# Layer norm ahead of the second attention: ScalarE instead of VectorE, another place for the moments, straight code instead of loops

## Chip, cores, metric

The kernel runs on one core of a Trainium2 chip. The metric is the device time of one execution in microseconds (us); the figure quoted for a kernel is the median of its runs. The engines are TensorE (PE; its weight loads are listed as PEld), VectorE (DVE), ScalarE (ACT), GpSimd (POOL) and SyncE (SP), which here issues most DMAs. Each engine works through its own queue in order; they meet at semaphores.

## The reference, cut to what matters

The input is 4 sequences of 1024 tokens with 128 features. Four blocks follow, each of the form `x = x + block(layernorm(x))`: a retention network, a mixture of experts with balanced routing, an attention, and a top-2 mixture of experts. The change concerns the third, ahead of its similarity matrix:

```python
n = (x - mean(x)) / sqrt(var(x) + 1e-5)         # per token
qk = silu(n @ wqk + bqk)
q = qk * gamma[0] + beta[0]
k = qk * gamma[1] + beta[1]
v = silu(n @ wv + bv)
attn = laplacian(q @ k.T / 1024 + rel_bias)     # causal, per sequence
x = x + attn @ v
```

## The kernel before, in words

The 4096 tokens are 32 tiles of 128 tokens (partitions) by 128 features, held in SBUF as `X`. They are worked on in `NG` = 8 groups of four tiles; group g uses buffer u = g % 2 of everything that has two. `add_moe(b)` (L1560) adds the expert results of sequence b (two groups, 1024 wide) to `X` once they are back from HBM.

For each group the stage does:

- moments (`ln_begin`, L467 and L472): DVE's statistics of the four tiles, a wait for them, and four aggregates, which give mean and variance in `mv`;
- root (`ln_root`, L477 and L479): POOL adds epsilon and raises to the power -0.5, which gives `rstd`;
- normalise (`ln_end`, L484): DVE subtracts the mean and multiplies by `rstd`, four instructions of 128x128, into `xn`;
- transposes (L789) of the four tiles on PE into one PSUM bank, and ACT's copy of it to `xT` (L1137);
- products with `wqk` (L867, two matmul records) and `wv` (L870) on PE, into PSUM;
- ACT's Silu of the first (L1144), with its bias; DVE's addition of the bias of v (L1572), and then ACT's Silu of v (L1146);
- two DVE instructions that make q and k of the Silu's result (L1576). They are the second half of `make_qk(g)`, whose first half is the addition at L1572.

The first similarity product (L888) waits for q, k and v of all groups. Ahead of ACT's first Silu its table is loaded (L1133), and behind the last the Gelu table (L1151).

The order is written out by hand for each engine. DVE's queue is, in a loop over h of two groups per pass: normalise(g+2), moments(g+3), make_qk(g), with the first and last groups written out around it, and `add_moe` 0 to 3 all ahead of the loop. ACT's queue for group g is `silus(g)`: copy(g+1), Silu of qk(g), Silu of v(g). PE's is transposes(g+1), wqk(g), wv(g). POOL's loop is root(g) for g = 0 to 7. The transposes wait on `ln_out`, which counts the groups normalised. In the first layer norms of the kernel (`root` at L1799 to L1805, `normalise` at L1034) the split between engines is another: POOL also makes mean times rstd and its negative, and ACT normalises with these as bias and scale per partition.

Of the kernel before, what the change touches and what calls it, by code (L numbers as in the profile page):

```python
# [20 lines left out]
ALU = mybir.AluOpType  # L21
ACT = mybir.ActivationFunctionType
AX = mybir.AxisListType

P = 128
# [4 lines left out]
NG = NT // 4  # L30
# [94 lines left out]
def after(n):  # L125

    return n + 1 + CREDIT


def mega_kernel(nc, w, out):  # L130
    with ExitStack() as ctx:
        def sb(name, shape, dt=F32):
            return ctx.enter_context(nc.sbuf_tensor(name, shape, dt))

        def sem(name):
            return ctx.enter_context(nc.semaphore(name))

        X = sb("X", [P, NT, P])
# [5 lines left out]
        zeros = sb("zeros", [P, P])  # L144

        vectors = sb("vectors", [P, sum(n for _, _, n in COLUMNS)])
        repeated = sb("repeated", [P, sum(n for _, _, n in REPEATED)])

        def packed(buf, table):
            views, c = [], 0  # L150
            for _, _, n in table:
                views.append(buf[:, c:c + n])
                c += n
            return views
# [72 lines left out]
        mv = sb("mv", [P, 2, 4, 2])  # L227
        veps = sb("veps", [P, 2, 4])
        rstd = sb("rstd", [P, 2, 4])
# [4 lines left out]
        norm_ve, norm_rs, norm_ms, norm_nb = [sb(name, [P, 2, 20]) for name in ("norm_ve", "norm_rs", "norm_ms", "norm_nb")]  # L234
        xn = sb("xn", [P, 3, 512])
# [82 lines left out]
        def YT(h, u):  # L318

            return R[:].rearrange("p (g t) d -> p g (t d)", t=4)[:, 2 * h + u, :]  # L320
# [3 lines left out]
        def counter(name, engine):  # L324
            s = sem(name)
            names.setdefault(engine, []).append(s)
            return s
# [8 lines left out]
        ln_rstd = counter("ln_rstd", "pool")  # L336
        ln_out = counter("ln_out", "dve")
# [24 lines left out]
        t4_ps = counter("t4_ps", "pe")  # L362
# [79 lines left out]
        block_out = [sem(f"block_out{k}") for k in range(4)]  # L442
        back = v_rep_in
        top_added = sem("top_added")
        gates_ok = sem("gates_ok")
        second_weighed = sem("second_weighed")

# [17 lines left out]
        def ln_begin(dve, tiles, k, u):  # L465
            for j, t in enumerate(tiles):
                last = nc.vector.bn_stats(stats[:, u, j, :], t)  # L467
            last.then_inc(ln_stats, 1)
            dve.wait_ge(ln_stats, after(k))
            dve.sem_inc(passed, 1)  # L470
            for j in range(len(tiles)):
                last = nc.vector.bn_aggr(mv[:, u, j, :], stats[:, u, j, :])  # L472
            last.then_inc(ln_moments, 1)

        def ln_root(pool, n, k, u):
            pool.wait_ge(ln_moments, after(k))
            nc.gpsimd.tensor_tensor(veps[:, u, 0:n], mv[:, u, 0:n, 1], eps4[:, 0:n], ALU.add).then_inc(ln_veps, 1)  # L477
            pool.wait_ge(ln_veps, after(k))
            nc.gpsimd.tensor_tensor(rstd[:, u, 0:n], veps[:, u, 0:n], mhalf[:, 0:n], ALU.pow).then_inc(ln_rstd, 1)  # L479

        def ln_end(dve, tiles, outs, k, u):
            dve.wait_ge(ln_rstd, after(k))
            for j, (t, o) in enumerate(zip(tiles, outs)):
                last = nc.vector.tensor_scalar(o, t, mv[:, u, j, 0:1], rstd[:, u, j:j + 1],  # L484
                                               ALU.subtract, ALU.mult)
            last.then_inc(ln_out, 1)

        def quarters(ap):
            return [ap[:, P * j:P * (j + 1)] for j in range(4)]


        LN_ATT = 0
# [42 lines left out]
        T4_ATT = 0  # L535
# [477 lines left out]
        def _(act):  # L1013
# [108 lines left out]
            for e in range(NE):  # L1122
                if e >= 2:
                    act.wait_ge(moe_y_ps, e - 1)
                for f in range(FF):
                    act.wait_ge(moe_h_ps, 4 * e + f + 1)
                    nc.scalar.activation(hid[:, e % 2, f, :], ps_h[f][:, :], ACT.Gelu_apprx_tanh,
                                         bias=moe_b1[:, e, f:f + 1]).then_inc(moe_h_sb, 1)
# [6 lines left out]
            def copy_att(G, u):  # L1135
                act.wait_ge(t4_ps, after(G))
                nc.scalar.activation(xT[:, u, :], ps_t4[:, :], ACT.Copy).then_inc(t4_sb, 1)  # L1137
            def silus(g):
                u = g % 2
                if g + 1 < NG:  # L1140
                    copy_att(T4_ATT + g + 1, 1 - u)
                act.wait_ge(qk_ps, after(g))
                act.wait_ge(qk_ready, after(g - 2))
                nc.scalar.activation(rows512[:, u, :], ps_h[2 * u][:, :], ACT.Silu, bias=bqk[:, 0:1]).then_inc(z_ready, 1)  # L1144
                act.wait_ge(v_added, after(g))
                nc.scalar.activation(YT(g // 2, u), YT(g // 2, u), ACT.Silu).then_inc(v_ready, 1)  # L1146
            copy_att(T4_ATT, 0)
            for g in range(NG):
                silus(g)

            nc.scalar.preload_act_table(ACT.Gelu)  # L1151
# [84 lines left out]
            for g in range(NG):  # L1236
                act.wait_ge(back[g], 16 * NK + 16 * 2)
                for t in range(4 * g, 4 * g + 4):
                    a = nc.scalar.activation(second[:, t, :], second[:, t, :], ACT.Identity, bias=zeros[:, 0:1],
                                             scale=top_gates[:, NT + t:NT + t + 1])  # L1240
# [4 lines left out]
        def _(dve):  # L1245
# [156 lines left out]
                    if dv == 7 and 0 <= p - 1 < NK:  # L1402
                        add_residual(p - 1)

            def x_tiles(h, u):
                return [X[:, 8 * h + (4 * u + j), :] for j in range(4)]

            X_groups = X[:, :, :].rearrange("p (g t) d -> p g (t d)", t=4)


# [146 lines left out]
            def add_moe(b):  # L1557
                dve.wait_ge(moe_back[b], 16)
                x, r = [m[:, TPS * b:TPS * (b + 1), :].rearrange("p t d -> p (t d)") for m in (X, R)]
                nc.vector.tensor_tensor(x, x, r, ALU.add).then_inc(moe_added, 1)  # L1560
                dve.wait_ge(moe_added, b + 1)


            def att_begin(h, u):
                ln_begin(dve, x_tiles(h, u), 2 * h + (LN_ATT + u), u)
            def att_end(h, u):
                dve.wait_ge(t4_ps, after(2 * h + (T4_ATT + u - 2)))
                ln_end(dve, x_tiles(h, u), quarters(xn[:, u, :]), 2 * h + (LN_ATT + u), u)
            def make_qk(h, u):
                dve.wait_ge(v_ps, after(2 * h + u))  # L1570
                v = YT(h, u).rearrange("p (t d) -> p t d", t=4)
                nc.vector.tensor_tensor(v, ps_h[2 * u + 1][:, :].rearrange("p (t d) -> p t d", t=4),  # L1572
                                        bv.unsqueeze(1).to_broadcast([P, 4, P]), ALU.add).then_inc(v_added, 1)
                dve.wait_ge(z_ready, after(2 * h + u))
                for j, dst in enumerate((qT_all, kT_all)):
                    last = nc.vector.tensor_scalar(dst.rearrange("p (g n) -> p g n", n=512)[:, 2 * h + u, :],  # L1576
                                                   rows512[:, u, :], gamma[:, j:j + 1], beta[:, j:j + 1],
                                                   ALU.mult, ALU.add)
                last.then_inc(qk_ready, 1)
            add_moe(0)  # L1580
            att_begin(0, 0)
            att_begin(0, 1)
            add_moe(1)
            att_end(0, 0)
            att_begin(1, 0)
            att_end(0, 1)
            add_moe(2)
            add_moe(3)
            with dve.Fori(0, NG // 2 - 2) as h:
                for u in range(2):  # L1590
                    att_end(h + 1, u)
                    att_begin(h + (1 + u), 1 - u)
                    make_qk(h, u)
            att_end(NG // 2 - 1, 0)
            att_begin(NG // 2 - 1, 1)
            make_qk(NG // 2 - 2, 0)
            att_end(NG // 2 - 1, 1)
            for g in range(NG - 3, NG):
                make_qk(g // 2, g % 2)


# [22 lines left out]
            def top_begin(g):  # L1624
                ln_begin(dve, x_tiles(g // 2, g % 2), LN_TOP + g, g % 2)
            def top_end(g):
                dve.wait_ge(t4_ps, after(T4_TOP + g - 2))
                if g >= 2:
                    dve.wait_ge(y_out[g % 2], 16 * (g // 2))
                ln_end(dve, x_tiles(g // 2, g % 2), quarters(xn[:, g % 2, :]), LN_TOP + g, g % 2)  # L1630
# [78 lines left out]
            for i in range(2 * NT):  # L1709
                h, k = i // 8 % 2, i % 8  # L1710
# [72 lines left out]
        def _(pool):  # L1783
# [103 lines left out]
                        out=moe_d, out_offset=bass.IndirectOffsetOnAxis(ap=routed_token[:, 4 * e + j:4 * e + j + 1], axis=0),  # L1887
                        in_=routed[e][:, P * j:P * (j + 1)], in_offset=None).then_inc(moe_stored, 16)

            with pool.Fori(0, NG // 2) as h:  # L1890
                for u in range(2):
                    ln_root(pool, 4, 2 * h + (LN_ATT + u), u)

            for i in range(NU):
                n = UNITS[i][4]
# [51 lines left out]
```

## Time and profile before

| | us |
|---|---|
| median of three runs | 1205.75 |
| lowest and highest | 1204.09, 1205.82 |
| the profiled execution | 1204.24 |
| its span, first to last instruction | 1202.5 |

| engine | busy us | share of the span |
|---|---|---|
| DVE | 811.7 | 68% |
| PE | 721.0 | 60% |
| POOL | 635.8 | 53% |
| ACT | 523.9 | 44% |

The span is a row of stages, each waiting for the one before, so the shares over the whole are averages over stages with different limits. The stage that the change touches reaches from about 701 to 740 us of the span. The granted clock of PE is given as a share of 2.4 GHz; the level 0.50 is 1.2 GHz.

### The profile page before, as it was taken

What the parts mean: (1) busy time and instruction counts of PE and PEld (TensorE: products, weight loads), DVE (VectorE), ACT (ScalarE), POOL (GpSimd) and SP (SyncE); (2) the same over time, 40 slices, a digit from 0 to 9 for tenths busy, and PEclk for the clock granted to TensorE, in tenths of its full rate; (3) what the DMA queues carried; (4) which work ended last, traced back from release to release, by engine and by line L of the source; (5) the groups of instructions that cost most, each with busy time, mean ns of one, the idle gap of its engine ahead of it and who ended that gap; (6) DMA issues with size and microseconds to landing.
All of it is one profiled execution on the core that took longest, in us unless ns stands there. A gap on an engine that the chain in (4) does not pass through costs nothing.

```text
span 1202.5 us, 15721 instructions
## 1 busy us (share of the span) xinstructions
PE 721.0 (60%) x3925; PEld 480.6 (40%) x3925; DVE 811.7 (68%) x2394; ACT 523.9 (44%) x1149; POOL 635.8 (53%) x652
## 2 busy tenths in 40 slices
PE   2558888887667410000149936777668457878880
PEld 1124444544344310000126724545534247777770
DVE  2899888898853428888840167999955975444445
ACT  3346766666546500000005315777645014444444
POOL 1899999999965400000047732444421027777770
PEclk9779999999978555555559969999789559999996
DMA  3876574563320150000051130000011001111118
GB/s 100 211 157 151 115 157 109 129 144 77 70 79 18 35 140 0 0 0 0 0 162 58 51 81 1 1 1 1 0 41 30 1 16 47 49 49 49 50 48 218
DMA packets 68283, 79.53 MB, mean 66 GB/s; under 512 B 7520, under 2 KB 42720, under 8 KB 68224
## 3 DMA queue, kind: packets, MB, share of 16 engines
q1 hardware_dynamic: 61568, 65.21, 21.9%
q0 software_dynamic: 6656, 13.64, 3.6%
q8 instruction: 23, 0.38, 0.1%
q14 instruction: 36, 0.29, 0.1%
HBM read 31.71 MB, written 13.57 MB: 38 GB/s over the span
## 4 chain that ended last, share of the span: by engine, by line
POOL 29%; issue 21%; DVE 20%; PE 18%; ACT 5%; DMA 5%; SPq 1%; DVEq 0%; POOLq 0%; ACTq 0%
POOL top_d L1926 5%; POOL x_rows L1916 5%; DVE hid L1614 4%; POOL decays L1822 4%; POOL arena L1813 3%; POOL arena L1822 3%; POOL norm_rs L1801 3%; POOL R L1826 3%; PE ps L924 3%; PE ps L838 2%; PE ps L855 2%; DMA x_rows<-y_d,decays 2%; PE ps L742 1%; PE ps L710 1%; PE ps L720 1%
## 5 line engine op out<-in xcount | busy, mean ns | idle before, releaser
L1875 POOL DMA_INDIRECT R<-tokens_d,routed_token x32 | 30.5, 954 | 205.2 <-DVE routed_token L1551 195.8
L1916 POOL DMA_INDIRECT x_rows<-y_d,decays x72 | 77.8, 1081 | 81.7 <-DVE decays L1728 60.0
L804 PE MATMUL ps<-digits,count 128*128 128x16 f16 x56 | 10.9, 195 | 140.4 <-DVE xT L1478 140.4
L1119 ACT ACTIVATE xT<-ps,vectors 128x512 f32<-128x512 f32 x8 | 6.2, 771 | 201.7 <-PE ps L830 201.7
L1331 DVE TENSOR_TENSOR_SCAN decay_rows<-ps,decay_rows,arena 128x512 f32<-128x512 f32 x64 | 81.2, 1270 | 15.5 <-POOL arena L1813 15.1
L1034 ACT ACTIVATE xn<-R,norm_nb,norm_rs 128x128 f32<-128x128 f32 x160 | 64.8, 481 | 57.3 <-POOL norm_nb L1805 56.9
L1900 POOL TENSOR_TENSOR hid<-hid 128x512 f32<-128x512 f32 (+3 forms) x48 | 47.9, 997 | 78.0 <-DVE hid L1614 49.5
L1614 DVE RECIPROCAL hid<-hid 128x512 f32<-128x512 f32 (+3 forms) x32 | 83.1, 2619 | 7.5 <-ACT hid L1169 7.2
L1331 DVE TENSOR_TENSOR_SCAN decay_rows<-ps,arena 128x512 f32<-128x512 f32 x64 | 77.4, 1209 | 13.9 <-POOL arena L1813 13.8
L1926 POOL DMA_INDIRECT top_d<-x_rows,decays x72 | 71.4, 992 | 28.9 <-issue 18.9
L1219 ACT ACTIVATE hid<-ps,k_slots 128x128 f32<-128x128 f32 x288 | 81.7, 373 | 2.6 <-PE ps L982 2.6
L1822 POOL TENSOR_TENSOR decays<-decay_rows,q_quads 128x512 f32<-128x512 f32 x64 | 81.2, 1271 | 0.0
L1822 POOL TENSOR_TENSOR arena<-decay_rows,q_quads 128x512 f32<-128x512 f32 x64 | 80.7, 1271 | 0.8 <-DVE decay_rows L1331 0.8
L1212 ACT ACTIVATE q_quads<-ps 128x128 f32<-128x128 f32 x72 | 20.0, 277 | 138.0 <-PE ps L974 138.0
L991 PE MATMUL ps<-moe_w,hid 128*128 128x128 f32 x576 | 79.6, 282 | 0.3 <-ACT hid L1219 0.3
L982 PE MATMUL ps<-q_quads,moe_w 128*128 128x128 f32 x576 | 78.2, 280 | 1.7 <-ACT q_quads L1212 1.6
L710 PE MATMUL ps<-xT,ffn_w 128*128 128x512 f32 x128 | 68.8, 651 | 15.5 <-ACT x_rows L1072 13.9
L742 PE MATMUL ps<-ffn_w,hid 128*128 128x128 f32 x512 | 65.3, 289 | 19.2 <-ACT hid L1078 11.2
L742 PEld LDWEIGHTS ps<-ffn_w,hid 128*128 128x128 f32 x512 | 62.4, 203 | 32.3 <-ACT hid L1078 22.0
L982 PEld LDWEIGHTS ps<-q_quads,moe_w 128*128 128x128 f32 x576 | 71.7, 196 | 2.6 <-ACT hid L1219 1.7
L904 PE MATMUL ps<-R,hid 128*128 128x128 f32 x288 | 48.8, 314 | 37.5 <-POOL hid L1904 18.7
L991 PEld LDWEIGHTS ps<-moe_w,hid 128*128 128x128 f32 x576 | 70.5, 193 | 1.1 <-ACT hid L1219 0.5
(268 smaller groups left out, 2028.7 us busy)
## 6 DMA issues: line engine op xcount, KB each, us to landing
moe_w<-v_sb SPq DMA_DIRECT2D x128, 256.0 KB, 4.9
X<-in_L_attn_x_dram SPq DMA_DIRECT2D x4, 512.0 KB, 5.7
moe_w<-in_L_ffn_w_dram SPq DMA_DIRECT2D x8, 256.0 KB, 4.9
moe_w<-in_L_ffn_w_dram SPq DMA_DIRECT2D x1, 2048.0 KB, 10.4
tokens_d<-xn SPq DMA_DIRECT2D x8, 256.0 KB, 2.3
decay_rows<-in_L_ffn_W_dram SPq DMA_DIRECT2D x1, 2048.0 KB, 10.3
R<-moe_d SPq DMA_DIRECT2D x4, 512.0 KB, 6.2
y_d<-xn SPq DMA_DIRECT2D x8, 256.0 KB, 2.3
```

Of the source, the lines that this page charges most:

```text
L710: nc.tensor.matmul(ps_ring[(f + 1) % 2][:, :], ffn1_w[:, l, P * f:P * (f + 1)], xT[:, 1, :], start=True, stop=True).then_inc(h_ps, 1)
L742: m = nc.tensor.matmul(ps_out[:, P * j:P * (j + 1)], hid[:, k % 2, f, P * j:P * (j + 1)], ffn2_w[:, l, f, :], start=(f == 0), stop=(f == F ...
L904: x = nc.tensor.matmul(ps_av[group % 2][:, P * j:P * (j + 1)], w_sb[:, i % 2, c:c + P], v_all[:, TPS * b + m, :], start=m == 0 and j == 0, ...
L982: m = nc.tensor.matmul(ps_bh[u][:, P * f:P * (f + 1)], w1_now[:, k, P * f:P * (f + 1)], block_xT[:, u, :], start=True, stop=True)
L991: m = nc.tensor.matmul(ps_by[u], rows512[:, u, P * f:P * (f + 1)], w2_now[:, k, P * f:P * (f + 1)], start=f == 0, stop=f == FF - 1)
L1034: a = nc.scalar.activation(dst[:, j, :], rows_of(src, k)[:, j, :], ACT.Identity, bias=norm_nb[:, u, c + j:c + j + 1], scale=norm_rs[:, u, ...
L1219: a = nc.scalar.activation(rows512[:, u, P * f:P * (f + 1)], ps_bh[u][:, P * f:P * (f + 1)], ACT.Relu, bias=b1_now[:, k, f:f + 1])
L1331: nc.vector.tensor_tensor_scan(state[:, dv, :], gamma_ps.to_broadcast([P, 512]), kv_ring[:, T % 4, :], state[:, dv, 511:512] if k % 2 else ...
L1614: nc.vector.reciprocal(recip_sb[:, i % 2, 0:n], z_sb[i % 3][:, 0:n]).then_inc(recip_ok, 1)
L1822: nc.gpsimd.tensor_tensor(qs_ring[T % 8], state[:, dv, :], q_sb[:, k % 2, :], ALU.mult).then_inc(qs_ok, 1)
L1916: nc.gpsimd.indirect_dma_start(out=block_x[:, b % 4, :], out_offset=None, in_=y_d, in_offset=bass.IndirectOffsetOnAxis(ap=token_of[:, b:b ...
L1926: nc.gpsimd.indirect_dma_start(out=top_d, out_offset=bass.IndirectOffsetOnAxis(ap=choice_of[:, b:b + 1], axis=0), in_=block_y[:, b % 4, :] ...
```

## The change

POOL's root of this stage gets two more instructions per group, which write `norm_ms` (mean times rstd) and `norm_nb` (its negative), the buffers of the first layer norms. ACT normalises each group with four Identity instructions, bias `norm_nb` and scale `rstd`, and counts `ln_out`. In ACT's queue normalise 0 and 1 stand ahead of copy(0), and normalise(g+2) ahead of `silus(g)`. DVE keeps moments and `make_qk`; moments(g) for g of 2 and more wait until group g-2 is normalised. DVE's queue is now `add_moe(0)`, moments 0 and 1, `add_moe(1)`, and for each g moments(g+2), then `add_moe(2)` (g = 1) or `add_moe(3)` (g = 3), then `make_qk(g)`. The loops of DVE and POOL in this stage are written out.

```diff
+            def normalise_att(g):
+                u = g % 2
+                act.wait_ge(att_root, 2 * g + 2)
+                act.wait_ge(t4_ps, after(T4_ATT + g - 2))
+                for j, t in enumerate(x_tiles(g // 2, u)):
+                    a = nc.scalar.activation(xn[:, u, P * j:P * (j + 1)], t, ACT.Identity, bias=norm_nb[:, u, j:j + 1],
+                                             scale=rstd[:, u, j:j + 1])
+                a.then_inc(ln_out, 1)
+            normalise_att(0)
+            normalise_att(1)
             copy_att(T4_ATT, 0)
             for g in range(NG):
+                if g + 2 < NG:
+                    normalise_att(g + 2)
                 silus(g)
...
-            def att_begin(h, u):
-                ln_begin(dve, x_tiles(h, u), 2 * h + (LN_ATT + u), u)
-            def att_end(h, u):
-                dve.wait_ge(t4_ps, after(2 * h + (T4_ATT + u - 2)))
-                ln_end(dve, x_tiles(h, u), quarters(xn[:, u, :]), 2 * h + (LN_ATT + u), u)
+            def att_moments(g):
+                if g >= 2:
+                    dve.wait_ge(ln_out, after(LN_ATT + g - 2))
+                ln_begin(dve, x_tiles(g // 2, g % 2), LN_ATT + g, g % 2)
...
             add_moe(0)
-            att_begin(0, 0)
-            att_begin(0, 1)
+            att_moments(0)
+            att_moments(1)
             add_moe(1)
-            att_end(0, 0)
-            att_begin(1, 0)
-            att_end(0, 1)
-            add_moe(2)
-            add_moe(3)
-            with dve.Fori(0, NG // 2 - 2) as h:
-                for u in range(2):
-                    att_end(h + 1, u)
-                    att_begin(h + (1 + u), 1 - u)
-                    make_qk(h, u)
-            att_end(NG // 2 - 1, 0)
-            att_begin(NG // 2 - 1, 1)
-            make_qk(NG // 2 - 2, 0)
-            att_end(NG // 2 - 1, 1)
-            for g in range(NG - 3, NG):
+            for g in range(NG):
+                if g + 2 < NG:
+                    att_moments(g + 2)
+                if g in (1, 3):
+                    add_moe((g + 3) // 2)
                 make_qk(g // 2, g % 2)
...
-            with pool.Fori(0, NG // 2) as h:
-                for u in range(2):
-                    ln_root(pool, 4, 2 * h + (LN_ATT + u), u)
+            for g in range(NG):
+                u = g % 2
+                ln_root(pool, 4, LN_ATT + g, u)
+                pool.wait_ge(ln_rstd, after(LN_ATT + g))
+                nc.gpsimd.tensor_tensor(norm_ms[:, u, 0:4], mv[:, u, :, 0], rstd[:, u, :], ALU.mult).then_inc(att_root, 1)
+                pool.wait_ge(att_root, 2 * g + 1)
+                nc.gpsimd.tensor_tensor(norm_nb[:, u, 0:4], zeros[:, 0:4], norm_ms[:, u, 0:4], ALU.subtract).then_inc(att_root, 1)
```

## Rows read from the trace of the kernel before

**Rows 1.** Stage table: window, its us, busy us per engine, PE's clock, DMA, GB/s.

```profile
717.00:721.10 4.10, 2.41 (x14) 1.74 (x14) 3.79 (x15) 1.69 (x5) 1.41 (x2) 1.00 0.01 2
```

**Rows 2.** Timeline, one period: start, us, instruction, idle before it and its releaser.

```profile
715.83 0.99 DVE L1576 TENSOR_SCALAR moe_w<-hid,vectors 128x512 f32 x2
716.98 1.12 DVE L484 TENSOR_SCALAR xn<-X,mv,rstd 128x128 f32 x4 [0.15 <-POOL rstd L479]
718.01 0.87 DVE L467 BATCH_NORM_STATS2 stats<-X 128x6 f32 x4
719.03 0.38 DVE L472 BATCH_NORM_AGGREGATE mv<-stats 128x2 f32<-128x6 f32 x4 [0.15 <-DVE stats L467]
719.34 0.69 DVE L1572 TENSOR_TENSOR R<-ps,repeated 128x512 f32 x1
719.49 0.20 POOL L477 TENSOR_TENSOR veps<-mv,eps 128x4 f32<-128x4 f32 x1 [2.62 <-DVE mv L472]
719.77 1.21 POOL L479 TENSOR_TENSOR rstd<-veps,mhalf 128x4 f32<-128x4 f32 x1
720.06 0.63 ACT L1146 ACTIVATE R<-R 128x512 f32<-128x512 f32 x1 [2.42 <-DVE R L1572]
720.60 0.58 ACT L1137 ACTIVATE xT<-ps 128x512 f32<-128x512 f32 x1
721.07 0.68 ACT L1144 ACTIVATE hid<-ps,vectors 128x512 f32<-128x512 f32 x1
721.13 1.11 DVE L484 TENSOR_SCALAR xn<-X,mv,rstd 128x128 f32 x4 [0.20 <-POOL rstd L479]
```

**Rows 3.** Timeline, the stage's first microseconds.

```profile
704.48 1.04 POOL L479 TENSOR_TENSOR rstd<-veps,mhalf 128x4 f32<-128x4 f32 x1
706.54 1.15 DVE L484 TENSOR_SCALAR xn<-X,mv,rstd 128x128 f32<-128x128 f32 x4
710.05 1.12 PE L789 MATMUL ps<-small,xn 128*128 128x128 f32 x4 [1.18 <-DVE xn L484]
712.67 1.92 PE L870 MATMUL ps<-wv,xT 128*128 128x128 f32 x8
712.86 1.12 DVE L484 TENSOR_SCALAR xn<-X,mv,rstd 128x128 f32 x4 [0.47 <-DVE X L1560]
```

**Rows 4.** Timeline, POOL's and ACT's layer norm in the kernel's first layer.

```profile
399.01 0.21 POOL L1805 TENSOR_TENSOR norm_nb<-zeros,norm_ms 128x12 f32<-128x12 f32 x1
399.26 1.65 ACT L1034 ACTIVATE R<-R,norm_nb,norm_rs 128x128 f32<-128x128 f32 x4 [4.59 <-POOL norm_nb L1805]
400.81 1.63 ACT L1034 ACTIVATE R<-X,norm_nb,norm_rs 128x128 f32<-128x128 f32 x4
...
417.24 1.01 POOL L1801 TENSOR_TENSOR norm_rs<-norm_ve,mhalf 128x4 f32<-128x4 f32 x1
418.32 0.20 POOL L1803 TENSOR_TENSOR norm_ms<-norm_mv,norm_rs 128x4 f32<-128x4 f32 x1
418.60 0.20 POOL L1805 TENSOR_TENSOR norm_nb<-zeros,norm_ms 128x4 f32<-128x4 f32 x1
```

**Rows 5.** Timeline, DVE released by ACT's normalise there.

```profile
402.48 0.87 DVE L1279 BATCH_NORM_STATS2 norm_st<-R 128x6 f32<-128x128 f32 x4 [4.99 <-ACT R L1034]
```

**Rows 6.** Timeline of PE, the stage's end.

```profile
734.59 0.66 PE L789 MATMUL ps<-small,xn 128*128 128x128 f32 x4 [1.65 <-DVE xn L484]
740.49 1.10 PE L888 MATMUL ps<-moe_w 128*128 128x512 f32 x2 [1.74 <-DVE moe_w L1576]
```

**Rows 7.** PE after an idle stretch: timeline, and the stage table's row.

```profile
750.38 2.05 PE L904 MATMUL ps<-R,hid 128*128 128x128 f32 x8 [4.27 <-POOL hid L1904]
...
750.00:754.00 4.00, 3.62 (x11) 2.62 (x12) 3.30 (x4) 3.40 (x8) 2.54 (x5) 0.50 0.00 0
```

**Rows 8.** Timeline of ACT, a Silu table load and what follows.

```profile
12.25 1.28 ACT L1081 ACT_TABLE_LOAD   x1 [12.25 <-DMA repeated<-in_repeated_dram]
13.54 3.18 ACT L1034 ACTIVATE R<-X,norm_nb,norm_rs 128x128 f32<-128x128 f32 x8
```

More of the change, by code:

```diff
@@ L444, in mega_kernel @@
         top_added = sem("top_added")
+        att_root = sem("att_root")
         gates_ok = sem("gates_ok")
@@ L486, in ln_end, with x_tiles @@
             last.then_inc(ln_out, 1)
+        def x_tiles(h, u):
+            return [X[:, 8 * h + (4 * u + j), :] for j in range(4)]
         def quarters(ap):
@@ L1403, in _ @@
                         add_residual(p - 1)
-            def x_tiles(h, u):
-                return [X[:, 8 * h + (4 * u + j), :] for j in range(4)]
             X_groups = X[:, :, :].rearrange("p (g t) d -> p g (t d)", t=4)
```

## The prediction

> **What bounds the kernel now.** I read the stage table first, since the edit touches one stage only, from the return of the expert results (701.5 us) to the first similarity product (740.49 [rows 6]). The reader is to see that in its middle a group of four tiles takes 4.1 us, with VectorE (DVE) busy 3.79 of them, TensorE (PE) 2.41, ScalarE (ACT) 1.69, GpSimd (POOL) 1.41, at full granted clock [rows 1]. Then the timeline of one period says how: on DVE normalise at 716.98, statistics 718.01, aggregate 719.03, v bias 719.34, then the q/k pair, and the next normalise at 721.13; the waits for POOL before the two normalises are 0.15 and 0.20 us [rows 2]. DVE's own work is the period. ACT waits 2.42 us for DVE's v bias, POOL 2.62 for DVE's moments: both have slack [rows 2]. Last I asked why POOL's root, 1.5 us long, costs DVE only 0.15: the moments of group g+3 are computed ahead of `make_qk(g)`, and POOL works beside that.
>
> **The change, as orders of queues.** Write m(g) for moments, n(g) for normalise, QK(g) for the two q/k instructions of `make_qk(g)`. Before, DVE's queue is n(g+2), m(g+3), make_qk(g). After, it is m(g+2), make_qk(g), m(g+3), make_qk(g+1): moments run one group less far ahead of `make_qk` than before. ACT's queue becomes n(g+2), copy(g+1), silu of qk(g), silu of v(g). QK(g) waits for that first silu. Follow it round: m(g+2) on DVE; root on POOL; n(g+2) on ACT, which waits for it with copy(g+1) and silu(g) queued behind; QK(g) on DVE, which waits for silu(g) with m(g+3) queued behind. Every arrow is a wait or the order of a queue, so this is one closed circle per group, and its length is the new period.
>
> **The circle, step by step.**
> - m, from the first statistics (718.01) to the aggregate's end (719.41): 1.40 [rows 2].
> - DVE to POOL, 719.41 to 719.49: 0.08 [rows 2].
> - POOL: eps to the power's start 0.28; the power 1.04 in one row, 1.21 beside DVE's v bias and q/k pair in another [rows 2, 3]; I take 1.15, as half of that company stays. Then the two added instructions, by the same pair of the first layer: 0.07 of wait, 0.28, 0.20 [rows 4]. Sum 1.98.
> - POOL to ACT: 0.04 (399.22 to 399.26) [rows 4].
> - n: four 128x128 with bias and scale per partition; from the first to the next group's first 1.55, a lone four 1.65 [rows 4].
> - copy to silu 0.47, silu 0.68 [rows 2].
> - ACT to DVE: 0.04 (402.44 to 402.48) [rows 5]; I take 0.07, nearer the 0.08 above.
> - QK: 0.99 to its end, less an overlap of 0.09 as n's rows show: 0.90 [rows 2, 4].
> Sum 1.40 + 0.08 + 1.98 + 0.04 + 1.55 + 0.47 + 0.68 + 0.07 + 0.90 = **7.17 us** a group in place of 4.15. With the fastest power and short waits 7.0, with the slowest and longer waits 7.4.
>
> What lies beside it: the v bias (0.69 [rows 2]) and, for g = 1 and 3, `add_moe` (some 1.2, as it fills DVE ahead of 706.54 [rows 3]) run on DVE while POOL and ACT work, some 4.8 us, and cost nothing; without that cover each costs its own length. PE's 2.4 us per group start after copy(g) and are due only at silu(g), most of a period later, even at half clock. ACT's silu of v falls into ACT's wait. The 1.03 us of normalising that DVE loses (716.98 to 718.01) were the bound and are no longer on any path: the gain is buried. m(g) also waits for n(g-2), done long before. The changed code issues no DMA, and SP's waits on `ln_out` concern the last layer's groups only, with the same counts.
>
> **Start.** The first power ends at 705.52 [rows 3]. POOL adds 0.55, so ACT starts at 706.11 and ends at 707.76; before, DVE ended at 707.69 [rows 3]. m(2) waits for it: 707.83 to 709.23; root done 711.29; n(2) 711.33 to 712.98; copy(1) 712.88; silu(0) 713.36 to 714.04. Copy(0), queued behind n(1), ends at 710.19, so transposes(1) slip from 710.05 to 710.30 and the first wv products end at 714.84 instead of 714.59 [rows 3]. The v bias starts at 714.95 and QK(0) at 715.55, against 715.83 [rows 2]: no loss yet. m(3) starts 0.90 later, at 716.45. From there each m is one circle on: m(7) at 716.45 + 4 x 7.17 = 745.13.
>
> **End.** m(7) plus 1.40 + 0.08 + 1.98 + 0.04 is the start of n(7), 748.63; 1.55 on starts copy(6), 0.6 long, and with a wait of 0.1 the last transposes start at 750.9. Before they start at 734.59, and from there to the first similarity product the queues' order is the same in both, 5.90 us [rows 6]. That gives 756.8: **+16.3 us**, with PE at full clock.
>
> **The clock.** PE now works 2.4 us of 7.17. In this trace it stood idle for 4.27 us before 750.38, and 750 to 754 was granted 0.50, so 1.2 GHz, where the present periods have 1.00 [rows 1, 7]. An idle stretch of 4.8 us per period makes the low level likely. The last stretch holds PE's 2.41 us once, and once more without the 0.66 of transposes [rows 1, 6]: 4.2 us, each piece waited for, which double at the low level; the first similarity pair is 1.10 more [rows 6]. So 0 to +5.3; I take +2.2, as that work itself may bring the clock back.
>
> **Straight code.** The pass over the loop's back branch takes 4.15 us (716.98 to 721.13), the one before it 4.12; entering the loop shows 0.47 us idle, at 712.86 [rows 2, 3], where DVE will wait in any case. I take 0, bounds -0.5 and +0.5.
> The Trainium skill ("Runtime: NRT & Kernel Launch", Instruction fetch mechanics) says that a taken branch can break the sequential prefetch and stall until code is fetched, which speaks for straight code. By that rule alone each pass would give something back; the row of the back branch leaves it 0.03 us.
>
> **Sum.** The profiled execution took 1204.24 us (span 1202.5, 1.74 around it); the median of three is 1205.75. 1204.24 + 16.3 + 2.2 = 1222.7, so **1223**. The 1.5 us up to the median stay in the range. What follows the stage only shifts.
>
> **Rivals.**
> A. Faster: what DVE gets rid of decides. DVE keeps 4.15 - 1.03 = 3.1 us per group, ACT has 1.55 + 0.47 + 0.68 + 0.54 = 3.24 [rows 2, 4]. Over the four full periods that gives 4 x 0.9 = 3.6 us: 1201. For it: DVE is busy nearly all the time and ACT idle for more than half of it [rows 1]. Against it: this needs m(g+3) done before ACT comes to n(g+3), and it stands behind QK(g) in DVE's queue. Chance 0.05.
> The Trainium skill ("Perfetto Trace Analysis", Optimizing Scalar/DVE Operations) says that where DVE is saturated, moving work to ScalarE may make sense; that rule is this rival. The trace agrees on the saturation.
> B. The circle holds and PE's clock stays up: 1220.5. For it: 1.00 is granted now. Against it: the row after 4.27 us of idleness. Chance 0.2.
> C. The circle holds, with low clock to the end (+5.3: 1225.8) or waits 0.1 us longer at four crossings of six circles (+2.4): 1226 to 1229. Nothing in the trace excludes it. Chance 0.12.
> D. Identity drops the Silu table, and a load of 1.28 us stands ahead of each of eight silus: +10, 1233. Against it: at 12.25 a Silu table is loaded, and eight Identity follow without another load [rows 8]; that they leave the table to Silu is then likely. Chance 0.02.
> E. Part of the circle is looser than I read it, and the time stays within 2 us: 0.02.
>
> **How the numbers follow.** The forecast has 0.59; with B and C the circle stands at 0.91, and D is slower too. A change under 0.2% (2.4 us) can't be told from none. Faster 0.05, same 0.02, slower 0.93. The range begins at 1217 (B with the 7.0 us circle, and some room) and ends at 1230 (C); A, D, E and the edges of C lie outside.
>
> **What would show it.** Right: DVE's q/k pairs 7.0 to 7.4 us apart in the middle; DVE waiting for ACT's silu, ACT for POOL's last small instruction some 3 us per group; no DVE-bound stretch; first similarity product at 757 to 759; granted clock well below 1.00 for part of the stage. Wrong: a period of 3.3 or 4.1, a table load between the silus, or q/k pairs that wait for something else.

## The result, and the profile after

The changed kernel takes 1227.76 us (median of 4 runs, 1226.08 to 1228.26), the kernel before, run beside it, 1205.78. The ratio is 1.0176, 95% interval 1.0158 to 1.0195: 22 us slower. The time lies in the range of the prediction, 4.8 us above its value of 1223.

Where the time went can be read from three marks that both programs have: the start of `add_moe(0)`, the first similarity product, and the end.

| us | before | changed | difference |
|---|---|---|---|
| start to `add_moe(0)` | 701.46 | 704.36 | +2.9 |
| `add_moe(0)` to first similarity product (the stage) | 39.03 | 58.83 | **+19.8** |
| from there to the end of the span | 462.0 | 463.0 | +1.0 |

These are one profiled execution of each kernel, so their sum, 23.7 us, need not be the 22 us between the medians.

The stage table of the changed kernel (window, its us, busy us of PE, PEld, DVE, ACT, POOL, granted clock, DMA share, GB/s), over its four stretches: to the first q/k pair, one period, first to sixth pair, and sixth pair to the first similarity product:

```profile
704.36:718.99 14.63, 6.23 (x23) 4.82 (x24) 6.58 (x27) 6.47 (x15) 5.56 (x12) 0.52 0.37 89
726.87:733.86 6.99, 4.50 (x16) 3.20 (x16) 2.85 (x11) 3.22 (x8) 1.60 (x4) 0.50 0.00 0
718.99:755.74 36.75, 19.25 (x69) 13.72 (x68) 16.48 (x58) 16.25 (x36) 9.79 (x20) 0.63 0.00 1
755.74:763.19 7.45, 5.71 (x24) 4.04 (x23) 4.21 (x8) 3.94 (x7) 0.00 (x0) 0.75 0.00 0
```

In a period of 6.99 us no engine is the limit any more: VectorE works 2.85 us of it, where it worked 3.79 of 4.10 [rows 1]. Each engine waits for the next. These are the rows of that period's timeline that lie on the circle. Left out, because they lie beside it, are TensorE's work, the v bias (730.94 to 731.63) and the Silu of v:

```profile
726.87 1.00 DVE L1588 TENSOR_SCALAR moe_w<-hid,vectors 128x512 f32<-128x512 f32 x2 [3.74 <-ACT hid L1148]
727.79 0.86 DVE L468 BATCH_NORM_STATS2 stats<-X 128x6 f32<-128x128 f32 x4
728.79 0.38 DVE L473 BATCH_NORM_AGGREGATE mv<-stats 128x2 f32<-128x6 f32 x4
729.25 0.20 POOL L478 TENSOR_TENSOR veps<-mv,eps 128x4 f32<-128x4 f32 x1 [5.15 <-DVE mv L473]
729.53 1.01 POOL L480 TENSOR_TENSOR rstd<-veps,mhalf 128x4 f32<-128x4 f32 x1
730.62 0.20 POOL L1896 TENSOR_TENSOR norm_ms<-mv,rstd 128x4 f32<-128x4 f32 x1
730.89 0.20 POOL L1898 TENSOR_TENSOR norm_nb<-zeros,norm_ms 128x4 f32<-128x4 f32 x1
731.13 1.65 ACT L1156 ACTIVATE xn<-X,norm_nb,rstd 128x128 f32<-128x128 f32 x4 [3.77 <-POOL norm_nb L1898]
732.68 0.57 ACT L1141 ACTIVATE xT<-ps 128x512 f32<-128x512 f32 x1
733.16 0.67 ACT L1148 ACTIVATE hid<-ps,vectors 128x512 f32<-128x512 f32 x1
733.86 1.00 DVE L1588 TENSOR_SCALAR moe_w<-hid,vectors 128x512 f32<-128x512 f32 x2 [2.23 <-ACT hid L1148]
```

Read it from top to bottom: q/k pair of group 1, moments of group 4 behind it, the root, the normalise of group 4, and behind that in ScalarE's queue the copy of group 3 and the Silu of group 2, which releases the q/k pair of group 2. But for 0.1 us between neighbours on one engine, no step overlaps another. The five periods are not equal, though: 7.88, 6.99, 7.89, 6.99 and 7.00. The long ones are those with an `add_moe`:

```profile
736.09 1.19 DVE L1573 TENSOR_TENSOR X<-X,R 128x1024 f32<-128x1024 f32 x1
736.25 1.09 POOL L478 TENSOR_TENSOR veps<-mv,eps 128x4 f32<-128x4 f32 x1 [5.16 <-DVE mv L473]
737.41 1.01 POOL L480 TENSOR_TENSOR rstd<-veps,mhalf 128x4 f32<-128x4 f32 x1
```

GpSimd's small addition took 1.09 us in place of 0.20. It ended 0.06 us after VectorE's 1024-wide one.

### The profile page after: what moved, and what is told of

Its sections match the earlier page's. It is cut to its first block, busy times and chain, and to the rows that moved or that the text cites. A ratio compares the mean times of both kernels' runs of the same rounds, so it can differ in the third digit from the quotient of the medians.

```text
span 1226.2 us, 15666 instructions
## 1 busy us (share of the span) xinstructions
PE 727.2 (59%) x3925; PEld 483.2 (39%) x3925; DVE 803.3 (66%) x2362; ACT 536.9 (44%) x1181; POOL 639.5 (52%) x668
## 3 DMA queue, kind: packets, MB, share of 16 engines
q1 hardware_dynamic: 61568, 65.21, 21.6%
## 4 chain that ended last, share of the span: by engine, by line
POOL 30%; issue 21%; DVE 20%; PE 17%; ACT 6%; DMA 4%; SPq 1%; DVEq 0%; POOLq 0%; ACTq 0%
POOL x_rows L1922 5%; POOL top_d L1932 5%; DVE hid L1616 4%; POOL decays L1824 4%; POOL arena L1815 3%; POOL arena L1824 3%; POOL norm_rs L1803 3%; POOL R L1828 3%; PE ps L928 3%; PE ps L842 2%; PE ps L859 2%; PE ps L746 1%; PE ps L714 1%; PE ps L724 1%; ACT R L1038 1%
```

## The experiments

The stage's length is used beside the total time. Each kernel has one profile, but where kernels share a stretch it comes out alike: the last one, at full clock, takes 5.40 to 5.45 us in all ten kernels that have it so. The whole is less steady: the program ahead of the stage is the same in all of these kernels, and yet `add_moe(0)` starts between 701.4 and 708.2 us in their profiles. In the table "g+3" means that moments(g+3) stand ahead of `make_qk(g)`, as in the kernel before.

| kernel | total against before, 95% interval | to 1st q/k pair | 1st to 6th pair | 6th pair to similarity | stage |
|---|---|---|---|---|---|
| before | 1 | 14.37 | 19.21 | 5.45 | 39.03 |
| changed | 1.0176 (1.0158 to 1.0195) | 14.63 | 36.75 | 7.45 | 58.83 |
| late moments, VectorE normalises | 1.0081 (1.0053 to 1.0109) | 12.76 | 28.91 | 5.43 | 47.10 |
| moments at g+3, ScalarE normalises | 1.0021 (1.0003 to 1.0038) | 14.36 | 19.93 | 5.42 | 39.71 |
| before, straight code | 0.9984 (0.9970 to 0.9998) | 13.89 | 19.03 | 5.44 | 38.36 |
| changed, `add_moe` all first | 1.0151 (1.0113 to 1.0190) | 15.79 | 34.97 | 5.41 | 56.17 |
| g+3, ScalarE, `add_moe` all first | 1.0004 (0.9981 to 1.0027) | 16.10 | 17.83 | 5.40 | 39.33 |
| the same, moments behind the v bias | 1.0078 (1.0052 to 1.0105) | 17.10 | 26.65 | 5.41 | 49.16 |
| changed, one more power | 1.0227 (1.0175 to 1.0278) | 15.80 | 41.61 | 7.85 | 65.26 |
| changed, TensorE kept busy | 1.0201 (1.0161 to 1.0242) | 14.65 | 36.78 | 9.70 | 61.13 |
| the same, none behind group 6 | 1.0153 (1.0135 to 1.0170) | 14.63 | 36.74 | 5.41 | 56.78 |
| g+3, normalise split in halves | 1.0003 (0.9992 to 1.0015) | 14.07 | 17.66 | 5.40 | 37.13 |
| g+3, ScalarE, `add_moe` in VectorE's gap | 1.0008 (0.9995 to 1.0020) | 14.50 | 17.82 | 5.40 | 37.72 |

### The order alone and the engine alone

The change does two main things: it puts the moments in another place, and normalising on another engine. The first two kernels do one each. (It also writes the loops out and moves `add_moe` 2 and 3 from ahead of the loop into it; kernels further down try these.)

The order alone, on the changed kernel (GpSimd's two added instructions and ScalarE's normalise go out too, and VectorE normalises groups 0 and 1 ahead of the loop):

```diff
             for g in range(NG):
                 if g + 2 < NG:
                     att_moments(g + 2)
                 if g in (1, 3):
                     add_moe((g + 3) // 2)
+                if g + 2 < NG:
+                    att_end(g + 2)
                 make_qk(g // 2, g % 2)
```

> The new place of the moments alone: as the changed kernel (straight code, moments(g+2) ahead of make_qk(g)), but VectorE normalises, directly behind the moments of the same group, and GpSimd makes no mean product. Circle theory: the order costs by itself, since VectorE now waits for the whole root. One period is moments 1.3, hop and root 1.5, normalise 1.0, v bias 0.6, q/k pair 0.9, so 5.3 to 5.5 us against 4.15; about +6 to +10 us, 1212 to 1216. Rival (the move to ScalarE is what costs, the order is harmless): about 1206, period 4.1.

Measured: 1.0081, which is 9.8 us, and periods of 5.42 us, as expected; two with `add_moe` are 6.33. The timeline of VectorE shows the wait for the root, which was 0.15 to 0.20 us [rows 2], at 1.48:

```profile
726.21 0.86 DVE L468 BATCH_NORM_STATS2 stats<-X 128x6 f32<-128x128 f32 x4
727.23 0.38 DVE L473 BATCH_NORM_AGGREGATE mv<-stats 128x2 f32<-128x6 f32 x4 [0.15 <-DVE stats L468]
729.08 1.12 DVE L485 TENSOR_SCALAR xn<-X,mv,rstd 128x128 f32<-128x128 f32 x4 [1.48 <-POOL rstd L480]
```

The engine alone, on the changed kernel:

```diff
             add_moe(1)
+            att_moments(2)
             for g in range(NG):
-                if g + 2 < NG:
-                    att_moments(g + 2)
                 if g in (1, 3):
                     add_moe((g + 3) // 2)
+                if g + 3 < NG:
+                    att_moments(g + 3)
                 make_qk(g // 2, g % 2)
```

> ScalarE alone: as the changed kernel, but VectorE's moments run at g+3 ahead of make_qk(g), as in the kernel before. Circle theory: the circle of 7.0 us is now spread over two groups, so a period is about 3.5 us, near ScalarE's own 3.2; TensorE's clock stays up; time 1203 to 1206. Rival (ScalarE's slower normalise or GpSimd's two added instructions are what costs): 1220 or more.

Measured: 1.0021, a median of 1210.47 us and so above what was expected; stage 39.71 us; the first four pairs' distances are 4.05 and 4.36 us in turn, the fifth 3.11. The instructions are those of the changed kernel, and 19 of its 20 us are gone. So the place of the moments is what costs. It is worth 8 us (47.10 against 39.03) with VectorE normalising and 19 (58.83 against 39.71) with ScalarE. (The 8 also hold `add_moe` 2 and 3 in the middle; the period by itself grows from 4.06 us, in the straight version below, to 5.42.) ScalarE's figure is larger because with ScalarE the copy, the Silu and two more instructions of GpSimd come into the circle. But periods of 3.5 us, half a circle, did not come. The two-group circle also held the 1.22 us of `add_moe` here: 8.41 us for two groups is about 1.22 more than the 7.23 that two groups take without it, in a kernel below.

### The loops

On the kernel before:

```diff
-            with dve.Fori(0, NG // 2 - 2) as h:
+            for h in range(NG // 2 - 2):
...
-            with pool.Fori(0, NG // 2) as h:
+            for h in range(NG // 2):
```

> The kernel before with the two loops of this stage written out and nothing else. Theory: nothing but the 0.47 us at the loop's entry, 1205 to 1206. Rival: straight code is what moved the parts outside the stage (2.9 us ahead of it and 1.0 behind it in the changed kernel's profile): 1208 to 1210.

Measured: 0.9984, stage 0.67 us shorter: 0.48 ahead of the first pair, where the loop's entry had 0.47 us of idleness [rows 3], and 0.04 per period. The total is not longer either, so straight code did not cost anything outside the stage.

### `add_moe` and GpSimd

```diff
             add_moe(1)
+            add_moe(2)
+            add_moe(3)
             for g in range(NG):
                 if g + 2 < NG:
                     att_moments(g + 2)
-                if g in (1, 3):
-                    add_moe((g + 3) // 2)
```

> The changed kernel with add_moe 2 and 3 next to add_moe 1, ahead of moments(2). Theory: the two long periods (7.88 us against 7.00) come from add_moe, with its two SBUF inputs, holding up GpSimd's first root instruction (1.09 us in place of 0.20); all periods then are 7.0, some 1.5 us of the time gained: 1226. Rival: the long periods stay (buffers or TensorE's late products set them): 1227.8.

Measured: all five periods 6.99 to 7.00. The two additions had cost 0.88 us each in the middle, 1.78 together; ahead of the loop they cost 1.16, so that moving them gains 0.6 us and not 1.5. The last stretch fell from 7.45 to 5.41 as well, which was not forecast and is the larger part of the stage's 2.7 us; it belongs to the clock, below.

The Trainium skill ("SBUF — State Buffer", Who interferes with whom) says that a VectorE instruction with two SBUF inputs contends with a GpSimd instruction that reads SBUF. Here the trace agrees: a 128x4 addition on GpSimd takes 1.09 us beside a 128x1024 one with two SBUF inputs, 0.20 otherwise.

### GpSimd's slack

```diff
                 pool.wait_ge(att_root, 2 * g + 1)
+                nc.gpsimd.tensor_tensor(norm_ve[:, g % 2, 4 * (g // 2):4 * (g // 2) + 4], eps4[:, 0:4], mhalf[:, 0:4], ALU.pow)
```

> The changed kernel with one more power instruction of 128x4 on GpSimd per group (it writes unused cells), ahead of the one that makes norm_nb. Circle theory: GpSimd is on the circle though it is idle for most of it, so each period grows by the full 1.0 to 1.1 us: 8.0 to 8.1 in place of 7.0, the stage 6 to 8 us longer. Rival (some other engine sets the period and GpSimd has slack, as its idle share says): the stage stays at 58.8.

Measured: the short periods are 7.97 us, 0.97 more, and the stage 65.26, 6.4 more. The long ones grew by as much, to 8.85. The added instruction in GpSimd's timeline:

```profile
732.22 0.20 POOL L1896 TENSOR_TENSOR norm_ms<-mv,rstd 128x4 f32<-128x4 f32 x1
732.50 1.01 POOL L1898 TENSOR_TENSOR norm_ve<-eps,mhalf 128x4 f32<-128x4 f32 x1
733.47 0.20 POOL L1899 TENSOR_TENSOR norm_nb<-zeros,norm_ms 128x4 f32<-128x4 f32 x1
```

In the changed kernel GpSimd is idle for three quarters of a period, and yet the 0.97 us added to it come back in full as 0.97 us per group. Idle time is not slack on a circle.

### The clock at the stage's end

```diff
                 m.then_inc(v_ps, 1)
+                if g < NG - 1:
+                    for k in range(5):
+                        nc.tensor.matmul(psum2[:, 512 * (k % 2):512 * (k % 2) + 512], wqk[:], xT[:, u, :], start=True, stop=True)
```

> The changed kernel with five more matmuls of 128x512 on TensorE behind the products of groups 0 to 6, into PSUM that nobody reads. Theory of the clock: the 2.0 us that the stage's end is longer (7.45 in place of 5.45 from the last-but-two q/k pair to the first similarity product) come from the 1.2 GHz level; with TensorE busy the clock is 1.00 and the end takes 5.5, the middle periods stay 7.0 (TensorE's burst is not on the circle). Rival: the end is longer for another reason and stays 7.4, or the added work itself delays the circle.

Measured: clock 1.00, middle periods 7.00, but the last stretch was 9.70 us. The five products behind group 6 stand ahead of the last `wqk` product and took 4.46 us there. That was a fault of the experiment, so it was run again with `g < NG - 2`:

> The changed kernel with the five added matmuls behind groups 0 to 5 only, so that none stands ahead of the last products. Theory of the clock: from the sixth q/k pair to the first similarity product 5.4 us in place of 7.45, the stage 56.8 to 57.3 us in place of 58.8. Rival (the added work behind group 6 wasn't what made the end 9.7 us long in the run before): above 7.4.

```profile
719.76:756.50 36.74, 36.74 (x134) 19.71 (x133) 16.48 (x59) 16.24 (x36) 9.79 (x20) 1.00 0.00 1
756.50:761.91 5.41, 3.67 (x23) 2.55 (x21) 4.20 (x8) 3.82 (x7) 0.00 (x0) 1.00 0.00 0
```

(Stage table, the same two stretches as the last two rows of the changed kernel's.) With TensorE busy all the time the granted clock is 1.00 instead of 0.63, and the middle takes the same 36.74 us: TensorE's speed is not on the circle. The end takes 5.41 us in place of 7.45. The clock costs 2.0 us there and nothing elsewhere.

### Cutting another arc, and two attempts to gain

```diff
             add_moe(1)
+            add_moe(2)
+            add_moe(3)
             att_moments(2)
             for g in range(NG):
-                if g in (1, 3):
-                    add_moe((g + 3) // 2)
                 if g + 3 < NG:
                     att_moments(g + 3)
```

> As ScalarE alone (moments at g+3), with add_moe 2 and 3 next to add_moe 1, so that they don't stand in the circle. Circle theory: the q/k pairs, 4.05 and 4.36 us apart with them, come to half a circle, 3.5; from add_moe(0) to the first similarity product about 38.7 us (39.7 with them inside, 39.0 before, 58.8 changed). Rival (VectorE's work is the limit here): no gain, since its work is the same.

Measured: pairs 3.37, 4.11, 3.12, 4.11, 3.12 us apart. Two groups take 7.23 us, 3.6 each, and that is near half a circle. In that stretch VectorE works 5.47 of the 7.23 us and its q/k pairs wait for the Silu (1.23 and 0.24 us), so VectorE's work was not the limit. ScalarE works 6.34 of them and is not far from being it. But with two more additions ahead of moments(2) the first pair comes 1.7 us later, and the stage, 39.33 us where 38.7 was expected, is no shorter than before.

The next kernel moves `att_moments(g + 3)` into `make_qk`, between the v bias and the wait for the Silu:

```diff
                                         bv.unsqueeze(1).to_broadcast([P, 4, P]), ALU.add).then_inc(v_added, 1)
+                if ahead < NG:
+                    att_moments(ahead)
                 dve.wait_ge(z_ready, after(2 * h + u))
```

> As the run above, but moments(g+3) stand between the v bias and the q/k pair of make_qk(g), so VectorE computes them while it would wait for the silu. This cuts the arc from the q/k pair to the moments. Circle theory: what is left is ScalarE's own work, 3.2 to 3.3 us a period; the stage takes 37.5 to 38.2 us. Rival (ScalarE or TensorE limit it at 3.5 anyway): 38.7.

This missed by far: stage 49.16 us; two groups take 10.3 us, once 11.1. The timeline shows why:

```profile
728.15 0.69 DVE L1584 TENSOR_TENSOR R<-ps,repeated 128x512 f32<-128x512 f32 x1 [2.28 <-PE ps L874]
728.76 0.86 DVE L468 BATCH_NORM_STATS2 stats<-X 128x6 f32<-128x128 f32 x4
...
735.22 1.00 DVE L1590 TENSOR_SCALAR moe_w<-hid,vectors 128x512 f32<-128x512 f32 x2 [2.28 <-ACT hid L1148]
...
737.35 1.91 PE L874 MATMUL ps<-wv,xT 128*128 128x128 f32 x8
...
739.30 0.69 DVE L1584 TENSOR_TENSOR R<-ps,repeated 128x512 f32<-128x512 f32 x1 [3.08 <-PE ps L874]
```

The moments no longer stand behind the q/k pair, but they do stand behind the v bias, which waits for TensorE's products. I had cut one arc and left out that the new place has a wait of its own. The circle now runs moments, root, normalise, copy, transposes, `wqk`, `wv`, v bias, moments, over two groups, with TensorE's whole burst on it: 734.76 to 739.26 in one turn, granted 0.50, so 1.2 GHz.

Two kernels were meant to beat both. The first is the straight version of before, in which VectorE normalises two tiles of each four and ScalarE two; the transposes wait for both, and GpSimd makes the bias as in the changed kernel:

```diff
-                ln_end(dve, x_tiles(h, u), quarters(xn[:, u, :]), 2 * h + (LN_ATT + u), u)
+                ln_end(dve, x_tiles(h, u)[0:2], quarters(xn[:, u, :])[0:2], 2 * h + (LN_ATT + u), u)
...
+                for j in (2, 3):
+                    a = nc.scalar.activation(xn[:, u, P * j:P * (j + 1)], X[:, 4 * g + j, :], ACT.Identity,
+                                             bias=norm_nb[:, u, j:j + 1], scale=rstd[:, u, j:j + 1])
+                a.then_inc(half_ok, 1)
```

> A version meant to beat both: the kernel before with straight code and its moments at g+3, VectorE normalises two of the four tiles and ScalarE the other two (GpSimd makes its bias). Theory: VectorE's work falls by 0.5 us a group and stays the limit or nearly so, the circle is spread over two groups (7.0 us); periods 3.5 to 3.7 us in place of 4.1, the stage 36 to 37 us in place of 39.0, total about 0.2% below before. Rival: with ScalarE's half waiting for GpSimd's added instructions, the period stays at 4.0 or more.

Measured: stage 37.13 us, just above what was expected and 1.9 shorter than before; 0.7 of that is the straight code, 1.2 the split. The periods are 3.33 to 3.79, 3.53 on average. The total is 1.0003 (0.9992 to 1.0015), and the expected 0.2% did not come.

The second is the one with ScalarE and moments at g+3, and with both additions directly ahead of `make_qk(0)`:

```diff
                 if g + 3 < NG:
                     att_moments(g + 3)
+                if g == 0:
+                    add_moe(2)
+                    add_moe(3)
                 make_qk(g // 2, g % 2)
```

> ScalarE alone, moments at g+3, with add_moe 2 and 3 directly ahead of make_qk(0), where VectorE waits 3.5 us for TensorE's first products. Theory: start as short as before (first q/k pair 14.4 us into the stage), circle half of 7.0 to 7.2, so the stage takes 37.8 to 38.6 us. Rival: the two additions hold GpSimd's root of group 3 up and the start is later by what they take, 39.3.

Measured: stage 37.72 us, 1.3 shorter, with the start at 14.50; total 1.0008 (0.9995 to 1.0020). Neither is a version that beats both. That the shorter stages don't show in the total is open. They would be 0.16% and 0.11% less, and both intervals end above that (0.9992 and 0.9995): about 2 us stand against them outside the stage. Over the twelve kernels, what the total gained or lost beyond the stage lies between -1.3 and +2.3 us, above nothing in ten of them. No run shows where it arises.

## Why the prediction was right, and where not

**The circle** was right, as a mechanism and in its order. VectorE's q/k pair waits for the Silu (14.4 us in all), ScalarE for GpSimd's last small instruction (21.6 us), GpSimd for the moments. It was forecast at 7.17 us and measured 7.00. The term of the power was mis-sized: 1.15 taken, 1.01 measured, since almost none of the company on VectorE that slows it stays. The order alone and the engine alone show that the moments' place is the cause; the rival of a saturated VectorE relieved (3.3 us periods) is refuted. The rule of the Trainium skill behind that rival ("Perfetto Trace Analysis", Optimizing Scalar/DVE Operations) comes into its own only once the circle is spread over two groups: then two groups take 7.23 us, 3.6 each, where they took 8.2 to 8.3 before. The rival of a table load ahead of each Silu is refuted too: ScalarE's first load in the stage stands at 762.86, behind the last Silu.

**"`add_moe` costs nothing"** failed. It lies beside GpSimd's work, as the step says, but it holds up the first instruction of the root by 0.88 us, twice. The row was in the trace before: GpSimd's second eps instruction of the stage took 1.04 us beside `add_moe(1)`, and I read only its neighbour, the power at 704.48 [rows 3]:

```profile
705.32 1.19 DVE L1560 TENSOR_TENSOR X<-X,R 128x1024 f32<-128x1024 f32 x1
705.52 1.04 POOL L477 TENSOR_TENSOR veps<-mv,eps 128x4 f32<-128x4 f32 x1
```

From the first to the sixth pair five circles were forecast, 35.9 us, and 36.75 measured: 0.17 x 5 too much for the circle, and 1.77 missing for the additions.

**The start** was 0.54 us too early: first pair 14.09 us into the stage by the sum, 14.63 measured. The same fault: `norm_ms` of group 0 took 0.96 us beside `add_moe(1)` (708.51, beside 708.22 to 709.41), and ScalarE began 5.47 us into the stage and not 4.65. Part of it was caught up in TensorE's queue.

**The end and the clock** were right in size: +2.2 taken, 2.0 measured, and shown to be the clock by the run with TensorE kept busy. That the value came so near is luck, though. In the changed kernel the low level lasted through the first of the two sets of products and no further:

```profile
756.16 1.92 PE L871 MATMUL ps<-xT,wqk 128*128 128x512 f32 x2
757.86 1.83 PE L874 MATMUL ps<-wv,xT 128*128 128x128 f32 x8
759.53 1.02 PE L871 MATMUL ps<-xT,wqk 128*128 128x512 f32 x2
```

With `add_moe` 2 and 3 moved ahead of the loop, TensorE's order of work there is the same and the stretch before had a low clock of 0.57 too, yet the last one was granted 1.00:

```profile
740.00:756.40 16.40, 9.48 (x33) 6.91 (x34) 5.88 (x24) 8.85 (x21) 3.21 (x8) 0.57 0.00 0
756.40:761.80 5.40, 3.66 (x23) 2.54 (x21) 4.19 (x8) 3.81 (x7) 0.00 (x0) 1.00 0.01 3
```

(Stage table of that kernel.) The prediction had no row that tells 0 from 2.0; its range from 0 to +5.3 held both.

**Straight code** was put at 0 for the changed kernel, because the loop's entry would lie in a wait. That was not run; in the kernel before it is worth 0.67 us. The prediction reads the rule on taken branches too widely when it says that each pass would give something back: the Trainium skill ("Runtime: NRT & Kernel Launch", Instruction fetch mechanics) ties the stall to a target outside the pages of code then held. Here the back branch showed 0.03 us.

**The sum.** The stage was forecast at 39.03 + 18.5 = 57.5 us and measured 58.83, 1.3 too little: 0.54 at the start, 0.9 in the middle, less 0.15 at the end. What VectorE's additions do to GpSimd accounts for more than that, and the shorter power takes part of it back. By its own mark, the first similarity product was to come at 757 to 759 us; it came at 763.19, or at 760.29 when the 2.90 us by which the stage starts later are taken off. The other 3.5 us of the miss lie outside: 1.5 is the median of before above its own profiled execution, which I named and did not add, and about 2 are neither in the stage nor in that. In the profiles the part ahead of the stage is 2.9 us longer and the part behind 1.0, with identical code. Over the thirteen profiles of this case the first of these varies by 6.8 us, with 701.46 near its low end, and the second by 7.3 (459.7 to 467.0). The kernel before, run again beside the experiments, had medians of 1206.3 to 1208.3. So I take most of it for scatter; it was not tested by itself, and a small part that goes with the change is not excluded.

## What to carry to other kernels

Before moving work off a saturated engine, write down each engine's queue with its waits and look for a closed path: its length divided by the number of groups it spans is a lower bound of the period, whatever the busy shares say. A step that prepares a later group has to stand ahead of the waits of the current one; moved behind one such wait, it cost 8 us here with VectorE normalising and 19 with ScalarE. When an arc is cut, ask what the new place waits for.

"Hidden beside another engine" is true only if the two don't share something: check in the trace that the other engine's instruction keeps its length in that company.

## What the hardware showed that I had not expected

- A 128x1024 addition with two SBUF inputs on VectorE stretched a 128x4 instruction on GpSimd from 0.20 to 1.09 us, and a power from 1.01 to 2.12 where two such additions followed each other (in the split kernel), while its own length stayed 1.19 to 1.24.
- Periods of 7.0 us with a burst of TensorE in each kept the granted clock at 0.50 to 0.67, though at that level TensorE was busy 4.5 of 7.0 us; filled up with idle products, it was 1.00 throughout.
